# Two graph layers over an 8192 x 8192 adjacency matrix: column sum made once per column, double tiles placed between single ones, VectorE's sums handed out one by one

## The chip, the cores and the metric

The kernel runs on one core of one Trainium2 chip, in one launch. The metric is the device time in microseconds. Engines: TensorE (PE in the profile, PEld for its weight loads), VectorE (DVE), ScalarE (ACT), GpSimd (POOL), SyncE (SP), which issues all transfers. Everything is float32.

## The reference

```
def _ggc(x, adj, W, wih, whh, bih, bhh):
    m = adj @ (x @ W)
    gi = m @ wih.T + bih
    gh = x @ whh.T + bhh
    i_r, i_z, i_n = jnp.split(gi, 3, axis=-1)
    h_r, h_z, h_n = jnp.split(gh, 3, axis=-1)
    r = jax.nn.sigmoid(i_r + h_r)
    z = jax.nn.sigmoid(i_z + h_z)
    n = jnp.tanh(i_n + r * h_n)
    return (1.0 - z) * n + z * x

h = jnp.maximum(_layernorm(x, axis=-1), 0.0)
h1 = jax.nn.relu(_ggc(h, adj, W1, wih1, whh1, bih1, bhh1))
return x + jax.nn.relu(_ggc(h1, adj, W2, wih2, whh2, bih2, bhh2))
```

x is 8192 x 64 and adj is 8192 x 8192 (256 MB). The two layers need two products adj @ features; the second needs h1, which the first makes.

## The kernel before

adj is cut into 16 x 16 tiles of 512 x 512 (1 MiB each), laid out so that a tile (i, j) holds block i's messages from block j. The program runs over rows t = 0 to 15, then a row 16 and a closing part (`LAST`). In row t it makes the first layer's messages of block t, and as soon as a column's h1 is known, a tile can serve the second layer as well. There are five ways in which a tile is used:

- *one* (single): first layer only, for columns j from t + 3 on (`ahead_product`, four matmuls of 128 x 512 with 64 columns of weights into the PSUM bank `up`).
- *two* (single): second layer only, a tile loaded again later (`late_products`, into a bank `late`, which VectorE then adds to `acc2`, line 615).
- *both* (double): for j < t, where h of column j and h1 of column j are both there, one load serves both layers. The four quarters of the tile (A) and of the columns (B: b11 and b21 from h1, b12 and b22 from h) are multiplied in Strassen's way with seven products (line 381) into the banks `low`. VectorE makes four sums of the tile's quarters for it (`block_sums`, lines 625 to 629), GpSimd four terms of the columns (`column_terms`, lines 315 to 320). Both buffers (`sums`, `terms`) hold two doubles, so the sums and terms of a double wait for the double two before it.
- *fore*: 12 tiles of rows 1 to 3, used full width.
- *held*: the three tiles next to the diagonal stay in `hold`, serve the first layer at the row's end and the second one a row later (*due* tiles, at place 6 of a row).

Three short tables set the order: `TURN[t]` lists the tiles of a row that come through the ring of seven 1 MiB buffers, `GATES_AT`, `TURN_AT` and `DUE_AT` say before which place of the next row the gate products, the transpose of h1 and the due tiles stand. Before the change a row lists first its singles and then all its doubles. Row 12, for instance, is one *one*, eight *two* and ten *both*. SyncE issues the loads in the same order; a load waits until the tile seven places ahead of it in the ring is used.

All engines take their work in program order. TensorE waits in a double for the last term before its ninth instruction (`terms_ready`), then for the second sum (`s1_ready`) and the fourth (`s4_ready`). VectorE makes the sums of a double two places ahead of TensorE (`LEAD`). GpSimd makes the terms as early as buffers allow.

At the end of a row the second message part is joined (`join_low`, lines 638 to 657), then `messages` (lines 666 and 668) writes the input of the gate products, which stand before the third tile of the next row. Rows 11 to 15 (`FORE_ROWS`) have early parts from the *fore* tiles, so their joining is longer.

Of the kernel before, what the change touches and what calls it, by code (L numbers as in the profile page):

```python
# [5 lines left out]
def adjacency_gru_two_layers(nc: bass.Bass, adj: bass.AP, x: bass.AP, x_feat: bass.AP, consts: bass.AP, out: bass.AP):  # L6
# [3 lines left out]
    N, D = 8192, 64  # L10
    P = 128
# [47 lines left out]

    CATS = 3  # L60

    LEAD = 2

    GATES_AT, TURN_AT, DUE_AT = 2, 5, 6

# [20 lines left out]
    FORE_ROWS = sorted({tile[0] for tile in EARLY})  # L86


    TURN = []
    for t in range(NB + 1):  # L90
        single = [("one", t, j) for j in ahead(t)] + [("two", i, j) for i, j in AGAIN[t]]
        double = [("both", t, j) for j in range(t if t < NB else 0) if (t, j) not in EARLY]
        cut = len(single)
        order, free = single[:cut], single[cut:]
        for k, tile in enumerate(double):
            upto = len(free) if k + 1 == len(double) else round((k + 0.5) * len(free) / len(double))
            taken = len(order) - cut - k
# [26 lines left out]
    doubles = [(i, j) for t in range(NB) for kind, i, j in TURN[t] if kind == "both"]  # L124
    double_at = {tile: m for m, tile in enumerate(doubles)}

    def fores_before(t):

        return max([group[tile] + 1 for tile in EARLY if tile[0] == t], default=0)
# [6 lines left out]
    with ctx:  # L136
# [16 lines left out]
        terms = sb("terms", [P, 2, 4, 2, D])  # L153
        joint = sb("joint", [P, HB])
        shared = sb("shared", [P, HB])
        left_m = sb("left_m", [P, BLK])
# [63 lines left out]
        bias_ready = sem("bias_ready")  # L220
        tile_done = sem("tile_done")
        terms_ready = sem("terms_ready")
        s1_ready = sem("s1_ready")
        s4_ready = sem("s4_ready")
        right_moved = sem("right_moved")
        shared_ready = sem("shared_ready")
# [64 lines left out]
        @block.gpsimd  # L291
        def _(pool):
            class Chain:
                n = 0

            def count(ins):
                Chain.n += 1
                ins.then_inc(pool_step, 1)
                return Chain.n

            def cat_state(q, row):

                if q >= 2:
                    pool.wait_ge(n_done, cat_freed(q))
                pool.tensor_copy(cat_of(q)[LO, 0:HB], hs[LO, row, :]).then_inc(cat_lo, 1)

            def column_terms(t, j):

                m = double_at[t, j]
                t1, t2, t3, t4 = (terms[:, m % 2, k] for k in range(4))  # L310
                b11, b12, b21, b22 = y[:, j, 0:2, Y2], y[:, j, 0:2, Y1], y[:, j, 2:4, Y2], y[:, j, 2:4, Y1]
                pool.wait_ge(h1_kept, j + 1)
# [12 lines left out]

            pool.memset(eps[:, :], EPS).then_inc(eps_set, 1)
            pool.memset(acc2[:, 0, :], 0.0).then_inc(zeroed, 1)
            for k, (b0, b1) in enumerate(PIECES):
                pool.wait_ge(h0_ready, k + 1)
                pool.tensor_copy(x_tok[:, b0 * C:b1 * C, :], y[:, b0:b1, :, Y1].rearrange("p b c d -> p (b c) d"))\  # L330
                    .then_inc(h0_flat, 1)

            for t in FORE_ROWS:
                pool.memset(acc2[:, t, :], 0.0).then_inc(zeroed, 1)
            pool.wait_ge(h0_kept, NB)
            for t in range(NB):
# [12 lines left out]
        def _(pe):  # L349
# [20 lines left out]
            def both_product(t, j):  # L370
# [6 lines left out]
                t1, t2, t3, t4 = (terms[:, m % 2, k] for k in range(4))  # L377
                b11, b21, b22 = y[:, j, 0:2, Y2], y[:, j, 2:4, Y2], y[:, j, 2:4, Y1]
# [213 lines left out]
        def _(dve):  # L592
# [24 lines left out]
            def block_sums(t, j):  # L617
# [4 lines left out]
                dve.wait_ge(ring_in[n % RING], 16 * (n // RING + 1))  # L622
                if m >= 2:
                    dve.wait_ge(tile_done, number[(1,) + doubles[m - 2]])
                at = count(dve.tensor_tensor(s3, a11, a21, ALU.subtract))  # L625
                dve.tensor_tensor(a21, a21, a22, ALU.add).then_inc(s1_ready, 1)  # L626
                dve.wait_ge(dve_step, at)
                step(dve.tensor_tensor(s2, a22, s3, ALU.subtract))  # L628
                dve.tensor_tensor(s4, a12, s2, ALU.subtract).then_inc(s4_ready, 1)  # L629

            def join_low(t):


                fore = t in FORE_ROWS
                part2 = acc2[:, t, :]
                dve.wait_ge(tile_done, number[1, t, t - 1])
# [3 lines left out]
                if not fore:  # L640
                    dve.tensor_tensor(part2[:, S_PART], joint[:, :], low[1][:, S_PART], ALU.subtract)
                    dve.tensor_copy(part2[:, N_PART], low[0][:, N_PART])
                dve.wait_ge(shared_moved, t)
                dve.tensor_tensor(left_m[HI, N_PART], low[1][HI, N_PART], shared[HI, :], ALU.add)
                ins = dve.tensor_tensor(left_m[HI, S_PART], joint[HI, :], shared[HI, :], ALU.add)
                if not fore:
                    ins.then_inc(low_kept, 1)
                else:

                    step(ins)  # L650
                    dve.wait_ge(late_added, fores_before(t))
                    step(dve.tensor_tensor(left_m[HI, :], left_m[HI, :], part2[HI, :], ALU.add))
# [4 lines left out]
                    dve.tensor_tensor(part2[LO, N_PART], low[0][LO, N_PART], part2[LO, N_PART], ALU.add)                        .then_inc(low_kept, 1)  # L657

            def messages(t):
                dst = cat_of(t)[HI, :]  # L660
# [1 line left out]
                if t >= 2:  # L662
                    dve.wait_ge(n_done, cat_freed(t))
                if t >= 1:
                    dve.wait_ge(low_kept, t)
# [139 lines left out]
```

## Time and profile before

| | |
|---|---|
| median of 3 runs | 968.44 us (968.39 to 968.97) |
| the profiled execution | 967.18 us, span 965.1 us, granted clock 0.996 |
| TensorE busy | 923.9 us (96%) |
| VectorE busy | 606.8 us (63%) |
| GpSimd busy | 352.5 us (37%) |
| ScalarE busy | 110.2 us (11%) |
| moved by DMA | 371.64 MB, mean 385 GB/s |

Times are in microseconds unless marked ns. A busy time is a sum of instruction lengths without overlap; matmuls are pipelined and their ends are modelled, so TensorE's pace is better read from the starts of its instructions in the timeline. Each float32 matmul shows as two records: a single tile is 8 records, a double 28. In a timeline a row gives the start, the length, engine, line, operation, what it writes and reads, how many records are merged, and in brackets the idle time before it with what ended it. `L381` is line 381 of the kernel.

### The profile page before, as it was taken

Reading aid. Unit: us, or ns where it says so; the run is one execution under the profiler, and the core shown is the slowest. Engines: PE = TensorE matmul, PEld = TensorE weight load, DVE = VectorE, ACT = ScalarE, POOL = GpSimd, SP = SyncE. Lnnn points to the kernel's source line nnn. Section 1 sums busy time; section 2 is a strip of 40 time slices with the busy share of each in tenths; the row PEclk is TensorE's granted clock in tenths of the full one; section 3 lists DMA queues with packets and bytes.
Section 4 is the critical chain, followed back from the end, with each engine's and each line's share of the span. In section 5 each row is a group of like instructions: output and inputs, shape, how many; then the busy total and the mean of one; then the engine's idle time right before and its main releaser. Section 6 shows DMA issues by size and latency. Waiting matters only on the chain.

```text
span 965.1 us, 14663 instructions
## 1 busy us (share of the span) xinstructions
PE 923.9 (96%) x5876; PEld 411.1 (43%) x5876; DVE 606.8 (63%) x939; ACT 110.2 (11%) x238; POOL 352.5 (37%) x497
## 2 busy tenths in 40 slices
PE   5899999999999999999999999999999999999996
PEld 1233334344353535353544535445354453553332
DVE  5311324255273738394866949769598795985887
ACT  3220101010101010101000010000100001002553
POOL 1210100114141517172543916539255492671100
PEclk9999999999999999999999999999999999999998
DMA  9999999999999999999999999999999899999992
GB/s 362 421 421 421 421 421 421 421 421 420 421 421 419 415 401 408 396 401 379 390 392 358 421 368 369 391 369 407 359 380 387 346 387 324 352 344 422 372 376 76
DMA packets 53636, 371.64 MB, mean 385 GB/s; under 512 B 5952, under 2 KB 8128, under 8 KB 8896
## 3 DMA queue, kind: packets, MB, share of 16 engines
q1 hardware_dynamic: 53568, 370.70, 95.7%
q8 instruction: 46, 0.75, 0.3%
q14 instruction: 22, 0.18, 0.0%
HBM read 368.58 MB, written 2.10 MB: 384 GB/s over the span
## 4 chain that ended last, share of the span: by engine, by line
PE 62%; POOL 26%; DMA 8%; issue 2%; DVE 1%; SPq 0%; POOLq 0%; ACT 0%; DVEq 0%
PE late L353 24%; PE up L353 20%; PE low L381 9%; DMA ring<-adj_tiles 8%; POOL terms L318 7%; POOL terms L316 7%; POOL terms L315 7%; POOL terms L320 5%; PE late L404 4%; PE hr_ps L430 1%; PE hr_ps L427 1%; PE iz_ps L427 1%; PE up L427 1%; PE hr_ps L448 0%; PE up L430 0%
## 5 line engine op out<-in xcount | busy, mean ns | idle before, releaser
L381 PE MATMUL low<-sums,terms 128*64 128x256 f32 x864 | 203.4, 379 | 0.0
L615 DVE TENSOR_TENSOR acc<-late,acc 128x512 f32<-128x512 f32 x136 | 93.8, 690 | 169.9 <-PE late L353 120.8
L353 PE MATMUL up<-ring,y 128*64 128x512 f32 x728 | 169.6, 603 | 16.0 <-DVE y L706 8.1
L381 PE MATMUL low<-ring,terms 128*64 128x256 f32 x864 | 160.8, 387 | 12.0 <-POOL terms L320 12.0
L353 PE MATMUL late<-ring,y 128*64 128x512 f32 x728 | 165.2, 596 | 0.0
L315 POOL TENSOR_TENSOR terms<-y 128x128 f32<-128x128 f32 x108 | 80.9, 749 | 175.5 <-PE low L381 172.6
L381 PEld LDWEIGHTS low<-sums,terms 128*64 128x64 f32 x864 | 118.4, 137 | 31.2
L324 POOL TENSOR_SCALAR hs<-mix_first 128x256 f32<-128x256 f32 x16 | 13.5, 844 | 303.1 <-DVE mix_first L722 303.1
L381 PEld LDWEIGHTS low<-ring,terms 128*64 128x64 f32 x864 | 83.9, 136 | 78.3 <-POOL terms L320 41.6
L381 PE MATMUL low<-ring,y 128*64 128x256 f32 x864 | 111.6, 379 | 0.0
L381 PE MATMUL low<-sums,y 128*64 128x256 f32 x432 | 110.9, 379 | 0.0
L353 PEld LDWEIGHTS up<-ring,y 128*64 128x64 f32 x728 | 49.6, 137 | 112.7 <-issue 92.4
L625 DVE TENSOR_TENSOR sums<-ring 128x512 f32<-128x512 f32 x108 | 90.9, 842 | 9.0 <-PE low L381 7.3
L626 DVE TENSOR_TENSOR ring<-ring 128x512 f32<-128x512 f32 x108 | 94.5, 875 | 0.0
L628 DVE TENSOR_TENSOR sums<-ring,sums 128x512 f32<-128x512 f32 x108 | 94.5, 875 | 0.0
L353 PEld LDWEIGHTS late<-ring,y 128*64 128x64 f32 x728 | 49.9, 137 | 97.2 <-issue 96.4
L629 DVE TENSOR_TENSOR sums<-ring,sums 128x512 f32<-128x512 f32 x108 | 85.6, 793 | 3.7
L316 POOL TENSOR_TENSOR terms<-y 128x128 f32<-128x128 f32 x108 | 84.9, 786 | 0.0
L318 POOL TENSOR_TENSOR terms<-y,terms 128x128 f32<-128x128 f32 x108 | 84.9, 786 | 0.0
L353 PE MATMUL late<-hold,y 128*64 128x512 f32 x360 | 80.6, 593 | 0.6 <-DVE acc L615 0.6
L353 PE MATMUL up<-hold,y 128*64 128x512 f32 x360 | 80.4, 593 | 0.5 <-DMA hold<-adj_tiles 0.5
L320 POOL TENSOR_TENSOR terms<-terms,y 128x128 f32<-128x128 f32 x108 | 75.5, 699 | 8.5
(107 smaller groups left out, 686.5 us busy)
## 6 DMA issues: line engine op xcount, KB each, us to landing
ring<-adj_tiles SPq DMA_DIRECT2D x302, 1024.0 KB, 10.2
hold<-adj_tiles SPq DMA_DIRECT2D x45, 1024.0 KB, 13.1
hold<-x_feat SPq DMA_DIRECT2D x2, 1024.0 KB, 10.1
out_feat<-hold SPq DMA_DIRECT2D x16, 128.0 KB, 5.8
hs<-x_tok SPq DMA_DIRECT2D x3, 384.0 KB, 14.3
cst<-consts SPq DMA_DIRECT2D x1, 518.0 KB, 6.8
hs<-x_tok SPq DMA_DIRECT2D x1, 512.0 KB, 11.8
hs<-x_tok SPq DMA_DIRECT2D x1, 256.0 KB, 5.8
```

What stands on the lines that cost most here:

```text
L315: at = count(pool.tensor_tensor(t1, b12, b11, ALU.subtract))
L316: pool.tensor_tensor(t3, b22, b12, ALU.subtract)
L318: at = count(pool.tensor_tensor(t2, b22, t1, ALU.subtract))
L320: pool.tensor_tensor(t4, t2, b21, ALU.subtract).then_inc(terms_ready, 1)
L353: last = pe.matmul(acc[half, :], st[:, c, cols], tile[:, c, :], start=first and c < 2, stop=True, skip_group_check=True)
L381: return pe.matmul(low[bank][half, part], st, moving, start=first, stop=True, skip_group_check=True)
L404: last = pe.matmul(late[g % 2][:, :], y[:, j, c, :], tile[:, c, :], start=c == 0, stop=True, skip_group_check=True)
L615: dve.tensor_tensor(acc2[:, row, :], late[g % 2][:, :], acc2[:, row, :], ALU.add).then_inc(late_added, 1)
L625: at = count(dve.tensor_tensor(s3, a11, a21, ALU.subtract))
L626: dve.tensor_tensor(a21, a21, a22, ALU.add).then_inc(s1_ready, 1)
L628: step(dve.tensor_tensor(s2, a22, s3, ALU.subtract))
L629: dve.tensor_tensor(s4, a12, s2, ALU.subtract).then_inc(s4_ready, 1)
```

## The change

T2 = b22 - b12 + b11 of a column does not depend on the row. GpSimd now makes it once per column, in the place of b12 in `y`, when the column's h1 is there (`column_sum`), and each double needs two GpSimd operations: t3 = T2 - b11 and t4 = T2 - b21 in one of 128 x 256 that reads T2 twice, and t1 = b22 - T2 in one of 128 x 128. From row 4 on, the first six singles of a row stand first and the other ones are spread between the doubles. VectorE's four sums become separate steps (`block_sum`) that a table (`SUMS_AT`) hands out over the places, two at a single and three at a double, unless the next place needs them; between the due tiles' additions one each. `join_low` is cut in two, and its second half stands behind `messages`.

```diff
-    LEAD = 2
+    AHEAD = 2
+    ROOM = {"one": 2, "two": 2, "fore": 3, "both": 3}
...
-        cut = len(single)
+        cut = len(single) if t < 4 else min(DUE_AT, len(single))
...
+        for n, (kind, i, j) in enumerate(TURN[t]):
+            room = ROOM[kind] + (len(due(t)) if n == DUE_AT else 0)
+            while steps:
+                p, k = steps[0]
+                at = places.index(p)
+                if p > n + 1 and (room <= 0 or p > n + AHEAD or at >= 2 and places[at - 2] >= n):
+                    break
+                SUMS_AT[t][n].append((TURN[t][p][1:], k))
+                room -= 1
+                del steps[0]
...
+            def column_sum(j):
+                b11, b12, b22 = y[:, j, 0:2, Y2], y[:, j, 0:2, Y1], y[:, j, 2:4, Y1]
+                pool.wait_ge(h1_kept, j + 1)
+                pool.wait_ge(tile_done, max(n for (layer, i, col), n in number.items() if layer == 1 and col == j
+                                            and (i <= j or (i, j) in EARLY)))
+                step(pool.tensor_tensor(b12, b12, b11, ALU.subtract))
+                step(pool.tensor_tensor(b12, b22, b12, ALU.subtract))
...
-                at = count(pool.tensor_tensor(t1, b12, b11, ALU.subtract))
-                pool.tensor_tensor(t3, b22, b12, ALU.subtract)
-                pool.wait_ge(pool_step, at)
-                at = count(pool.tensor_tensor(t2, b22, t1, ALU.subtract))
-                pool.wait_ge(pool_step, at)
-                pool.tensor_tensor(t4, t2, b21, ALU.subtract).then_inc(terms_ready, 1)
+                pool.tensor_tensor(terms[:, m % 2, 1:3], t2.unsqueeze(1).to_broadcast([P, 2, 2, D]),
+                                   y[:, j, :, Y2].rearrange("p (g u) d -> p g u d", g=2), ALU.subtract)
+                pool.tensor_tensor(terms[:, m % 2, 0], b22, t2, ALU.subtract).then_inc(terms_ready, 1)
...
             for t in range(NB):
                 if t >= 1:
                     keep_state(t - 1)
+                    column_sum(t - 1)
...
+            def block_sum(t, j, k):
+                if k == 0:
+                    dve.wait_ge(ring_in[n % RING], 16 * (n // RING + 1))
+                    if m >= 2:
+                        dve.wait_ge(tile_done, number[(1,) + doubles[m - 2]])
+                    dve.tensor_tensor(s3, a11, a21, ALU.subtract).then_inc(s3_ready, 1)
+                elif k == 1:
+                    dve.tensor_tensor(a21, a21, a22, ALU.add).then_inc(s1_ready, 1)
+                elif k == 2:
+                    dve.wait_ge(s3_ready, m + 1)
+                    dve.tensor_tensor(s2, a22, s3, ALU.subtract).then_inc(s2_ready, 1)
+                else:
+                    dve.wait_ge(s2_ready, m + 1)
+                    dve.tensor_tensor(s4, a12, s2, ALU.subtract).then_inc(s4_ready, 1)
...
             for t in range(NB + 1):
                 if t >= 1:
                     messages(t - 1)
+                if t >= 2:
+                    join_second(t - 1)
                 for n, (kind, i, j) in enumerate(TURN[t]):
                     first_layer(n, t)
+                    place = SUMS_AT[t][n]
                     if n == DUE_AT and t < NB:
                         for r in due(t):
                             add_late(r, [t - 1])
-                    for kind2, i2, j2 in TURN[t][n + LEAD:n + LEAD + 1]:
-                        if kind2 == "both":
-                            block_sums(i2, j2)
+                            for tile, k in place[:1]:
+                                block_sum(*tile, k)
+                            place = place[1:]
+                    for tile, k in place:
+                        block_sum(*tile, k)
                     if kind in ("two", "fore"):
                         add_late(i, [j])
                 if 1 <= t < NB:
-                    join_low(t)
+                    join_messages(t)
```

GpSimd's instructions at the start of row 7, the terms of its first two doubles, in the kernel before:

```order
L315 TENSOR_TENSOR terms<-y 128x128 [waits tile_done,h1_kept]
L316 TENSOR_TENSOR terms<-y 128x128
L318 TENSOR_TENSOR terms<-y,terms 128x128 [waits pool_step]
L320 TENSOR_TENSOR terms<-terms,y 128x128 [waits pool_step]
L315 TENSOR_TENSOR terms<-y 128x128 [waits tile_done,h1_kept]
L316 TENSOR_TENSOR terms<-y 128x128
L318 TENSOR_TENSOR terms<-y,terms 128x128 [waits pool_step]
L320 TENSOR_TENSOR terms<-terms,y 128x128 [waits pool_step]
```

and in the changed one, where L337 and L338 are `column_sum` and each double is L346 and L348:

```order
L337 TENSOR_TENSOR y<-y 128x2x64 [waits tile_done,h1_kept]
L338 TENSOR_TENSOR y<-y 128x2x64 [waits pool_step]
L346 TENSOR_TENSOR terms<-y 128x256 [waits tile_done,pool_step]
L348 TENSOR_TENSOR terms<-y 128x128
L346 TENSOR_TENSOR terms<-y 128x256 [waits tile_done]
L348 TENSOR_TENSOR terms<-y 128x128
```

The four operations of a double became two; two new ones on `y` stand once in front of them and wait for h1 of the column before.

VectorE in row 7 from the due tiles' additions (L615) on, in the kernel before (L625 to L629 are a double's four sums):

```order
L615 TENSOR_TENSOR acc<-late,acc 128x512 x4
L625 TENSOR_TENSOR sums<-ring 128x512
L626 TENSOR_TENSOR ring<-ring 128x2x256
L628 TENSOR_TENSOR sums<-ring,sums 128x512
L629 TENSOR_TENSOR sums<-ring,sums 128x512
L615 TENSOR_TENSOR acc<-late,acc 128x512
L625 TENSOR_TENSOR sums<-ring 128x512
L626 TENSOR_TENSOR ring<-ring 128x2x256
L628 TENSOR_TENSOR sums<-ring,sums 128x512
L629 TENSOR_TENSOR sums<-ring,sums 128x512
L615 TENSOR_TENSOR acc<-late,acc 128x512
```

and in the changed one (L644 is the addition, L655, L657, L660 and L663 the four sums), from the first due tile on:

```order
L644 TENSOR_TENSOR acc<-late,acc 128x512
L655 TENSOR_TENSOR sums<-ring 128x512
L644 TENSOR_TENSOR acc<-late,acc 128x512
L657 TENSOR_TENSOR ring<-ring 128x2x256
L644 TENSOR_TENSOR acc<-late,acc 128x512
L660 TENSOR_TENSOR sums<-ring,sums 128x512
L663 TENSOR_TENSOR sums<-ring,sums 128x512
L655 TENSOR_TENSOR sums<-ring 128x512
L657 TENSOR_TENSOR ring<-ring 128x2x256
L644 TENSOR_TENSOR acc<-late,acc 128x512
L660 TENSOR_TENSOR sums<-ring,sums 128x512
L663 TENSOR_TENSOR sums<-ring,sums 128x512
```

An addition now stands between the sums of doubles, and the additions of the singles come later in the row.

VectorE from the end of row 15's joining to row 16's first additions, in the kernel before (L666 and L668 are `messages`):

```order
L645 TENSOR_TENSOR left_m<-joint,shared 64x256
L652 TENSOR_TENSOR left_m<-left_m,acc 64x512
L653 TENSOR_TENSOR joint<-joint,low 128x256
L654 TENSOR_TENSOR acc<-acc,joint 64x256
L655 COPY acc<-joint 64x256
L656 COPY acc<-low 64x256
L657 TENSOR_TENSOR acc<-low,acc 64x256
L666 TENSOR_TENSOR cat_pair<-up,left_m 64x512
L668 TENSOR_TENSOR cat_pair<-cat_pair,m_up 64x512
L615 TENSOR_TENSOR acc<-late,acc 128x512 x2
```

and in the changed one (L698 and L700 are `messages`):

```order
L672 TENSOR_TENSOR left_m<-joint,shared 64x256
L676 TENSOR_TENSOR left_m<-left_m,acc 64x512
L698 TENSOR_TENSOR cat_pair<-up,left_m 64x512
L700 TENSOR_TENSOR cat_pair<-cat_pair,m_up 64x512
L685 TENSOR_TENSOR joint<-joint,low 128x256
L686 TENSOR_TENSOR acc<-acc,joint 64x256
L687 COPY acc<-joint 64x256
L688 COPY acc<-low 64x256
L689 TENSOR_TENSOR acc<-low,acc 64x256
L644 TENSOR_TENSOR acc<-late,acc 128x512 x2
```

The five operations from `joint<-joint,low` on moved behind the two of `messages`, and stand before the additions still.

## Rows read from the trace of the kernel before

**Rows 1.** Page part 4, the chain that ended last, shares by engine
```profile
PE 62%; POOL 26%; DMA 8%; issue 2%; DVE 1%; SPq 0%; POOLq 0%; ACT 0%; DVEq 0%
```

**Rows 2.** TensorE's waits, whole span: total us, times, longest us
```profile
PE low L381 <- POOL terms L320: 12.0, 57, 0.2
```

**Rows 3.** TensorE's waits, 350 to 880 us
```profile
PE hr_ps L427 <- issue: 2.4, 2, 2.1
...
PE late L353 <- DVE acc L615: 0.6, 1, 0.6
```

**Rows 4.** Timeline of TensorE, row 9's doubles: start us, length us, instruction
```profile
466.38 1.03 PE L381 MATMUL low<-ring,y 128*64 128x256 f32 x8
...
467.25 0.81 PE L381 MATMUL low<-ring,terms 128*64 128x256 f32 x5
...
468.33 0.59 PE L381 MATMUL low<-sums,terms 128*64 128x256 f32 x2
...
469.41 1.03 PE L381 MATMUL low<-ring,y 128*64 128x256 f32 x8
...
478.51 1.03 PE L381 MATMUL low<-ring,y 128*64 128x256 f32 x8
...
481.95 1.03 PE L381 MATMUL low<-ring,y 128*64 128x256 f32 x8
```

**Rows 5.** Timeline of GpSimd in row 9, late doubles
```profile
483.10 0.90 POOL L315 TENSOR_TENSOR terms<-y 128x128 f32<-128x128 f32 x1
...
483.96 0.91 POOL L316 TENSOR_TENSOR terms<-y 128x128 f32<-128x128 f32 x1
```

**Rows 6.** Timeline of VectorE in row 9, late doubles
```profile
484.47 0.94 DVE L626 TENSOR_TENSOR ring<-ring 128x512 f32<-128x512 f32 x1
...
485.34 0.94 DVE L628 TENSOR_TENSOR sums<-ring,sums 128x512 f32<-128x512 f32 x1
```

**Rows 7.** Timeline of GpSimd in row 3, VectorE not at sums
```profile
168.04 0.45 POOL L315 TENSOR_TENSOR terms<-y 128x128 f32<-128x128 f32 x1
...
168.45 0.45 POOL L316 TENSOR_TENSOR terms<-y 128x128 f32<-128x128 f32 x1
```

**Rows 8.** Timeline of VectorE in row 2, GpSimd at rest
```profile
144.41 0.69 DVE L626 TENSOR_TENSOR ring<-ring 128x512 f32<-128x512 f32 x1
...
145.01 0.69 DVE L628 TENSOR_TENSOR sums<-ring,sums 128x512 f32<-128x512 f32 x1
...
145.73 0.69 DVE L629 TENSOR_TENSOR sums<-ring,sums 128x512 f32<-128x512 f32 x1
```

**Rows 9.** Groups of GpSimd by shape: count, busy us, mean ns
```profile
L324 POOL TENSOR_SCALAR hs<-mix_first 128x256 f32<-128x256 f32 x16 | 13.5, 844 | 303.1 <-DVE mix_first L722 303.1
...
L330 POOL COPY hs<-y 128x512 f32<-128x512 f32 x1 | 0.6, 609 | 3.8 <-DVE y L706 3.8
```

**Rows 10.** Timeline of TensorE, two single tiles of row 12
```profile
622.31 1.89 PE L353 MATMUL up<-ring,y 128*64 128x512 f32 x8
...
624.03 1.89 PE L353 MATMUL late<-ring,y 128*64 128x512 f32 x8
```

**Rows 11.** Timeline of VectorE and TensorE, start of row 16
```profile
868.96 0.42 DVE L653 TENSOR_TENSOR joint<-joint,low 128x256 f32<-128x256 f32 x1
...
871.14 0.70 DVE L666 TENSOR_TENSOR cat_pair<-up,left_m 64x512 f32<-64x512 f32 x1
...
872.59 1.51 DVE L615 TENSOR_TENSOR acc<-late,acc 128x512 f32<-128x512 f32 x2
...
872.77 0.65 PE L427 MATMUL hr_ps<-cat_pair,cst 128*64 128x256 f32 x4 [2.06 <-issue]
...
874.38 1.94 PE L353 MATMUL late<-ring,y 128*64 128x512 f32 x8
```

**Rows 12.** Sums by stretch: us, engines' busy time, clock, DMA share, GB/s
```profile
250.00:300.00 50.00, 49.59 (x318) 21.32 (x316) 25.04 (x41) 4.88 (x11) 14.81 (x22) 1.00 1.01 421
...
800.00:850.00 50.00, 48.81 (x340) 23.34 (x338) 40.46 (x61) 3.53 (x8) 24.78 (x34) 1.00 0.92 352
```

More of the change, by code:

```diff
@@ L125, in adjacency_gru_two_layers @@
     double_at = {tile: m for m, tile in enumerate(doubles)}
+    SUMS_AT = []
+    for t in range(NB + 1):
+        places = [n for n, (kind, i, j) in enumerate(TURN[t]) if kind == "both"]
+        steps = [(p, k) for p in places for k in range(4)]
+        SUMS_AT.append([[] for _ in TURN[t]])
+        for n, (kind, i, j) in enumerate(TURN[t]):
[8 more added lines that the diff above has]
+                del steps[0]
     def fores_before(t):
@@ L152, in adjacency_gru_two_layers @@
         sums = sb("sums", [P, 2, 3, 2, HB])
-        terms = sb("terms", [P, 2, 4, 2, D])
+        terms = sb("terms", [P, 2, 3, 2, D])
         joint = sb("joint", [P, HB])
@@ L222, in adjacency_gru_two_layers @@
         terms_ready = sem("terms_ready")
+        s3_ready = sem("s3_ready")
         s1_ready = sem("s1_ready")
+        s2_ready = sem("s2_ready")
         s4_ready = sem("s4_ready")
@@ L294, in _, with step @@
                 n = 0
-            def count(ins):
+            def step(ins):
                 Chain.n += 1
                 ins.then_inc(pool_step, 1)
-                return Chain.n
+                pool.wait_ge(pool_step, Chain.n)
             def cat_state(q, row):
@@ L305, in cat_state @@
                 pool.tensor_copy(cat_of(q)[LO, 0:HB], hs[LO, row, :]).then_inc(cat_lo, 1)
+            def column_sum(j):
[5 more added lines that the diff above has]
+                step(pool.tensor_tensor(b12, b22, b12, ALU.subtract))
             def column_terms(t, j):
                 m = double_at[t, j]
-                t1, t2, t3, t4 = (terms[:, m % 2, k] for k in range(4))
-                b11, b12, b21, b22 = y[:, j, 0:2, Y2], y[:, j, 0:2, Y1], y[:, j, 2:4, Y2], y[:, j, 2:4, Y1]
-                pool.wait_ge(h1_kept, j + 1)
+                t2, b22 = y[:, j, 0:2, Y1], y[:, j, 2:4, Y1]
                 if m >= 2:
                     pool.wait_ge(tile_done, number[(1,) + doubles[m - 2]])
-                at = count(pool.tensor_tensor(t1, b12, b11, ALU.subtract))
-                pool.tensor_tensor(t3, b22, b12, ALU.subtract)
-                pool.wait_ge(pool_step, at)
-                at = count(pool.tensor_tensor(t2, b22, t1, ALU.subtract))
-                pool.wait_ge(pool_step, at)
-                pool.tensor_tensor(t4, t2, b21, ALU.subtract).then_inc(terms_ready, 1)
+                pool.tensor_tensor(terms[:, m % 2, 1:3], t2.unsqueeze(1).to_broadcast([P, 2, 2, D]),
+                                   y[:, j, :, Y2].rearrange("p (g u) d -> p g u d", g=2), ALU.subtract)
+                pool.tensor_tensor(terms[:, m % 2, 0], b22, t2, ALU.subtract).then_inc(terms_ready, 1)
             def keep_state(t):
@@ L376, in both_product @@
                 s3, s2, s4 = (sums[:, m % 2, k] for k in range(3))
-                t1, t2, t3, t4 = (terms[:, m % 2, k] for k in range(4))
-                b11, b21, b22 = y[:, j, 0:2, Y2], y[:, j, 2:4, Y2], y[:, j, 2:4, Y1]
+                t1, t3, t4 = (terms[:, m % 2, k] for k in range(3))
+                b11, t2, b21, b22 = y[:, j, 0:2, Y2], y[:, j, 0:2, Y1], y[:, j, 2:4, Y2], y[:, j, 2:4, Y1]
                 def product(bank, half, part, st, moving, first=False):
@@ L615, in add_late @@
                 dve.tensor_tensor(acc2[:, row, :], late[g % 2][:, :], acc2[:, row, :], ALU.add).then_inc(late_added, 1)
-            def block_sums(t, j):
+            def block_sum(t, j, k):
                 m, n = double_at[t, j], passing[1, t, j]
@@ L621, in block_sums, with join_messages @@
                 s3, s2, s4 = (sums[:, m % 2, k] for k in range(3))
[L622 to L636, printed above, removed]
+                if k == 0:
[11 more added lines that the diff above has]
+                    dve.tensor_tensor(s4, a12, s2, ALU.subtract).then_inc(s4_ready, 1)
+            def join_messages(t):
                 dve.wait_ge(right_moved, t)
@@ L639, in join_low, with join_second @@
                 dve.tensor_tensor(shared[LO, :], low[1][LO, N_PART], joint[LO, :], ALU.add).then_inc(shared_ready, 1)
-                if not fore:
-                    dve.tensor_tensor(part2[:, S_PART], joint[:, :], low[1][:, S_PART], ALU.subtract)
-                    dve.tensor_copy(part2[:, N_PART], low[0][:, N_PART])
                 dve.wait_ge(shared_moved, t)
                 dve.tensor_tensor(left_m[HI, N_PART], low[1][HI, N_PART], shared[HI, :], ALU.add)
-                ins = dve.tensor_tensor(left_m[HI, S_PART], joint[HI, :], shared[HI, :], ALU.add)
-                if not fore:
-                    ins.then_inc(low_kept, 1)
-                else:
-                    step(ins)
-                    dve.wait_ge(late_added, fores_before(t))
-                    step(dve.tensor_tensor(left_m[HI, :], left_m[HI, :], part2[HI, :], ALU.add))
+                step(dve.tensor_tensor(left_m[HI, S_PART], joint[HI, :], shared[HI, :], ALU.add))
+                if t in FORE_ROWS:
+                    dve.wait_ge(late_added, fores_before(t))
+                    step(dve.tensor_tensor(left_m[HI, :], left_m[HI, :], acc2[HI, t, :], ALU.add))
+            def join_second(t):
+                part2 = acc2[:, t, :]
+                if t not in FORE_ROWS:
+                    dve.tensor_tensor(part2[:, S_PART], joint[:, :], low[1][:, S_PART], ALU.subtract)
+                    dve.tensor_copy(part2[:, N_PART], low[0][:, N_PART]).then_inc(low_kept, 1)
+                else:
                     step(dve.tensor_tensor(joint[:, :], joint[:, :], low[1][:, S_PART], ALU.subtract))
@@ L656, in join_low @@
                     dve.tensor_copy(part2[HI, N_PART], low[0][HI, N_PART])
-                    dve.tensor_tensor(part2[LO, N_PART], low[0][LO, N_PART], part2[LO, N_PART], ALU.add)                        .then_inc(low_kept, 1)
+                    dve.tensor_tensor(part2[LO, N_PART], low[0][LO, N_PART], part2[LO, N_PART], ALU.add)\
+                        .then_inc(low_kept, 1)
             def messages(t):
@@ L664, in messages @@
                 if t >= 1:
-                    dve.wait_ge(low_kept, t)
                     step(dve.tensor_tensor(dst, up[t % 2][HI, :], left_m[HI, :], ALU.add))
```

## The prediction

> **What bounds the kernel now.** I read the chain of waits first: TensorE holds 62% of it, GpSimd 26%, the DMA 8% [rows 1]. So TensorE sets the end, and for a quarter of the span GpSimd sets TensorE. The waits say where: TensorE stood 57 times in front of a double tile for GpSimd's last term (L320) [rows 2], and between 350 and 880 us it waited for nothing else but two late gate products (2.4 us) and one addition (0.6) [rows 3]. No transfer is in that list.
>
> The timeline of TensorE gives the price. In row 9 the first doubles start 3.02 us apart (466.38 to 469.41), the later ones 3.45 (478.51 to 481.95) [rows 4]. Nothing in a double changed but the wait, so 0.43 us is lost in each late one. Counted by such starts over the trace, 57 doubles take 3.45: 2 in row 5, 3 in rows 6 and 7, 4 in row 8, 5 in row 9, 6 in each of rows 10 to 13, 8 in rows 14 and 15. That is the 57 of the waits.
>
> Why 3.45? GpSimd starts an operation every 0.86 us there and VectorE too, four of each per double [rows 5, 6]: 4 x 0.863 = 3.45. Alone, GpSimd starts one every 0.41 [rows 7] and VectorE every 0.60, with 0.72 where a sum needs the one just before [rows 8]. So one of GpSimd's operations and one of VectorE's take turns, and each GpSimd operation costs VectorE 0.86 - 0.60 = 0.26. GpSimd is the one that TensorE meets, because its terms are wanted 0.87 us into a double, while VectorE's last two sums are wanted only 1.95 us into it [rows 4].
>
> **The change part by part.** *Four operations per double become two.* The column's T2 is made once per row (two operations of 128x128). Per double there remain one 128x128 and one 128x256 operation, call it A. No row shows A. From below, it holds VectorE up no longer than its smaller neighbour, 0.26. From above: the 128x256 operation with one input (L324) takes 0.844 [rows 9]; with two inputs twice that, 1.69, which is 1.24 above the 0.45 of a 128x128 one [rows 7], so 1.50. Nearest is the copy that reads as many elements as A (512 per partition): 0.609 [rows 9], 0.16 above 0.45. I take 0.26 + 0.16 = 0.42.
>
> GpSimd then needs about 0.45 + 0.61 = 1.1 us per double alone and under 2 with VectorE in its way. A double's terms may start when the double two before it ends, 3.02 + 0.87 = 3.89 us ahead of need. The wait for L320 goes.
>
> *What is late next is VectorE.* Its four sums per double now take 4 x 0.60 + 0.12 + 0.26 + 0.42 = 3.20 us, against TensorE's 3.02. The sums too may start when the double two before ends, and the last is wanted 3.02 + 1.95 = 4.97 later. That leaves 4.97 - 3.20 = 1.77 in hand, and a run of doubles eats 0.18 each. The longest run is six (rows 14 and 15): 1.1. No wait.
>
> The singles between the doubles help. TensorE takes 1.72 for one [rows 10], VectorE adds it in 0.75 (two took 1.51 [rows 11]): 0.97 to catch up. Behind VectorE's wait for a single stand three sums of the double after next, since the next one's are already made by the order of the change: 0.75 + 3 x 0.60 + 0.68 = 3.2, wanted 4.97 later. The wait costs nothing; without that cover, see the third rival.
>
> So every double should take 3.02: 57 x 0.43 = 24.5, and 0.8 more in doubles that lost 0.02 to 0.11 where the wait began. **25.3 us.**
>
> *Column sum at the row's start.* GpSimd now waits for the row's h1 before its first terms: two column operations and two term operations, 2 us alone, 3.9 with all four in turns with VectorE. TensorE has three due tiles (3 x 1.72) and 0.87 to do meanwhile, 6.0. In rows 1 to 3 the wait is for an early tile, with two singles and 0.87 behind it, 4.3. Both hide it; uncovered it would be up to 4 us in each of 15 rows.
>
> *Joining split, second half after the messages.* At the end of row 15 the second half fills 868.96 to 871.14 and the messages start only then; the gate products follow at 872.77 [rows 11]. Now the messages start 2.18 earlier, which takes away the 2.1 of waiting there and the 0.3 at the row before [rows 3]. But the same five operations then stand before VectorE's additions. In row 16 the addition of the first single still ends near 873.3 (872.59 + 0.75), and TensorE's third single wants it. Gate products last 1.6 (872.77 to 874.38 [rows 11]), so it could go at 872.2 and waits 1.1. Net 1.0 there. In rows 13 to 15 one or two held tiles more (1.72 each) stand in front and hide it. Row 15's start, and row 14's due tiles, where four sums stood before an addition (the 0.6 wait [rows 3], 0.8 in the starts), give 0.5 + 0.8. **2.3 us.**
>
> *Transfers.* The order of tiles changes within a row, not their number. A row of 10 doubles loads 22 tiles of 1.05 MB; at the 421 GB/s of the first third [rows 12] that is 22 x 2.49 = 54.8 us, against 58.1 of TensorE at 3.02 (60.7 now). Rows 14 and 15: 49.8 and 52.3 against 56 and 59. The 352 GB/s late in the run [rows 12] is then a queue that waits for free buffers, not a limit. From row 5 on each row leaves 1 to 7 us, so nothing is added.
>
> Sum: 25.3 + 2.3 = 27.6, less 0.4 for small waits among the new neighbours (an estimate, about one wait of 0.03 per row), 27.2. The profiled execution took 967.18 (span 965.1); that gives 940.0. The median of the timed runs was 968.44, 1.26 more, so **941.2**.
>
> **Rivals.** *VectorE takes the place of GpSimd.* For a period x, a row with d doubles and s singles among them waits (d - 2)(x - 3.02) - 0.97 s - (4.97 - x). At x = 3.45 only rows 14 and 15 wait, 2 us: 943. If VectorE stood for the whole of each GpSimd operation, 0.45 and 0.61, x would be 2.52 + 1.06 = 3.58: rows 10 to 13 0.2 each, 14 and 15 together 5.0, so some 6 us: 947. For it: 3.20 is above 3.02 already. Against: the rows give 0.26, not 0.45, for one operation in turns.
>
> The Trainium skill, "SBUF — State Buffer", section "SBUF: two separate sides", says that the port pair which the two engines share is locked for a whole instruction and the loser fully blocks. By that rule x is 3.58 at worst and the time 947; this trace agrees that they exclude each other (0.60 becomes 0.86), and shows 0.26 as the price of one.
>
> *Slower: A is the new bound.* If A costs like L324 twice, x = 4 x 0.60 + 0.12 + 0.26 + 1.50 = 4.28. Rows 10 to 13 then wait 6.5 each, 14 and 15 about 10 each, 7 to 9 together 12: some 58 us, 999. It decides from x = 3.9 on, where the waits reach 27 us: A of about 1.3 us alone. For it: L324 has the same 256 elements and no faster relative. Against: the copy of 512 elements in 0.609.
>
> *VectorE's queue.* Sums that stand behind the wait for a single come late. 27 second-layer singles now stand among the doubles of rows 5 to 15; at 0.43 each (a late double of before) it is 12 us: 953. For it: VectorE takes its work in order. Against: the 1.7 us in hand.
>
> *Transfers bind.* If 352 to 395 GB/s were what the memory gives in the later rows, a tile took up to 2.98 and row 15's 21 tiles 62.6: rows 10 to 15 would keep their times, and only some 7 us of the gain be left: 961. Against: TensorE never waited for one there [rows 3].
>
> *It does not do what it says*: with as many turns as before the period stays, and the spread alone gives nothing: 967.
>
> **How the numbers follow.** Forecast 0.73 (939 to 944), VectorE bound 0.10 (943 to 950), its queue 0.07 (953), transfers 0.03 (961), no effect 0.02 (967), slower 0.05 (over 970). The range 939 to 950 holds the first two, a little over 8 in 10. Below 939 would need more than every wait that I found. A change of under 0.2% is what these runs cannot tell from none; faster is 0.73 + 0.10 + 0.07 + 0.03 = 0.93, same 0.02, slower 0.05.
>
> **What the profile after would show.** Starts of doubles 3.02 apart to the end of each row; no wait of TensorE for a GpSimd term; GpSimd busy at least 100 us less; VectorE's second and third sum still near 0.69 where GpSimd rests; gate products of row 16 without the 2.1 wait. A under 0.7 alone confirms its term; A over 1.3, or TensorE waiting for VectorE's sums in rows 10 to 13, or ring tiles in its list of waits, proves me wrong.

## The result, and the profile of the changed kernel

The changed kernel takes 939.08 us (median of 4 runs, 938.94 to 939.99) against 968.41 for the kernel before: ratio 0.970, 95% interval [0.969, 0.972], 29.3 us less. Forecast were 941.2, in a range of 939 to 950; the measured time lies at its lower edge. The profiled execution took 939.09 (span 937.0), 28.1 less than the one of before.

| | before | after |
|---|---|---|
| TensorE busy | 923.9 us (96%) | 910.4 us (97%) |
| VectorE busy | 606.8 us (63%) | 610.2 us (65%) |
| GpSimd busy | 352.5 us (37%) | 237.6 us (25%) |
| DMA mean | 385 GB/s | 397 GB/s |

The chain that ended last (part 4 of the page, shares by engine) no longer names GpSimd, where [rows 1] gave it 26%:

```profile
PE 89%; DMA 8%; DVE 1%; issue 1%; SPq 0%; ACT 0%; DVEq 0%
```

TensorE's waits over the whole span (total us, times, longest us) hold neither GpSimd nor VectorE's sums. [rows 2] had 57 waits for GpSimd:

```profile
PE up L382 <- DVE y L738: 8.1, 1, 8.1
PE up L382 <- DMA ring<-adj_tiles: 7.3, 16, 1.4
PE up L456 <- issue: 1.9, 1, 1.9
PE late L382 <- DVE acc L644: 0.8, 1, 0.8
PE hr_ps L471 <- ACT cst L587: 0.6, 1, 0.6
PE up L382 <- DMA hold<-adj_tiles: 0.5, 3, 0.2
```

What is left are the start (8.1), transfers in the first rows (7.3), the last gate products (1.9) and one addition (0.8). On the timeline of TensorE in row 9, which answers to [rows 4], doubles start 3.02 us apart with a single of 1.72 between them:

```profile
463.59 1.03 PE L410 MATMUL low<-ring,y 128*64 128x256 f32 x8
...
466.61 1.03 PE L410 MATMUL low<-ring,y 128*64 128x256 f32 x8
...
469.63 1.89 PE L382 MATMUL late<-ring,y 128*64 128x512 f32 x8
471.35 1.03 PE L410 MATMUL low<-ring,y 128*64 128x256 f32 x8
...
474.37 1.03 PE L410 MATMUL low<-ring,y 128*64 128x256 f32 x8
...
477.39 1.03 PE L410 MATMUL low<-ring,y 128*64 128x256 f32 x8
```

By the same starts (from the start of one tile to the start of the next) all 108 doubles of the run take 3.02, where 57 took 3.45. GpSimd a few doubles on, two operations per double and then rest (compare [rows 5]):

```profile
474.63 0.73 POOL L346 TENSOR_TENSOR terms<-y 128x256 f32<-128x256 f32 x1 [2.85 <-PE low L410]
475.32 0.91 POOL L348 TENSOR_TENSOR terms<-y 128x128 f32<-128x128 f32 x1
477.66 1.03 POOL L346 TENSOR_TENSOR terms<-y 128x256 f32<-128x256 f32 x1 [1.43 <-PE low L410]
478.64 0.90 POOL L348 TENSOR_TENSOR terms<-y 128x128 f32<-128x128 f32 x1
```

The 128x256 operation is A of the prediction. Where VectorE makes no sums, as at the start of row 12, it takes 0.69 from its start to the next one:

```profile
623.58 0.73 POOL L346 TENSOR_TENSOR terms<-y 128x256 f32<-128x256 f32 x1
624.27 0.46 POOL L348 TENSOR_TENSOR terms<-y 128x128 f32<-128x128 f32 x1
```

VectorE in row 9, one double's four sums and the next (compare [rows 6, 8]):

```profile
474.66 1.25 DVE L655 TENSOR_TENSOR sums<-ring 128x512 f32<-128x512 f32 x1 [0.47 <-PE low L410]
475.83 0.94 DVE L657 TENSOR_TENSOR ring<-ring 128x512 f32<-128x512 f32 x1
476.69 0.68 DVE L660 TENSOR_TENSOR sums<-ring,sums 128x512 f32<-128x512 f32 x1
477.40 0.69 DVE L663 TENSOR_TENSOR sums<-ring,sums 128x512 f32<-128x512 f32 x1
478.01 1.22 DVE L655 TENSOR_TENSOR sums<-ring 128x512 f32<-128x512 f32 x1
```

The sum that meets the 128x256 operation takes 1.17 us to the next start (474.66 to 475.83), the one that meets the 128x128 operation 0.86, the others 0.71 and 0.61: 3.35 for this double. That is more than TensorE's 3.02, and still TensorE does not wait: the singles let VectorE catch up (the runs without the spread, below, show the wait).

Row 16 answers to [rows 11], first on VectorE:

```profile
842.44 0.69 DVE L698 TENSOR_TENSOR cat_pair<-up,left_m 64x512 f32<-64x512 f32 x1
...
843.88 0.42 DVE L685 TENSOR_TENSOR joint<-joint,low 128x256 f32<-128x256 f32 x1
...
845.86 1.50 DVE L644 TENSOR_TENSOR acc<-late,acc 128x512 f32<-128x512 f32 x2
```

and on TensorE in the same stretch:

```profile
844.10 0.65 PE L456 MATMUL hr_ps<-cat_pair,cst 128*64 128x256 f32 x4
...
846.59 3.65 PE L382 MATMUL late<-ring,y 128*64 128x512 f32 x16 [0.81 <-DVE acc L644]
```

The messages (842.44) now stand in front of the five operations of the second half (843.88 on), the gate products no longer wait, and the third single waits 0.8 for the addition behind those five.

Where the 28.1 us of the profiled executions come from, by starts of tiles: 25.3 in the doubles, 0.9 at row 14's due tiles, 0.5 at row 15's gate products, 1.3 in row 16, 0.3 in the last gate products, less 0.2 in the first rows. The 0.3 is not the change's: these products ran at a granted clock of 0.86 before (955 to 958 us) and of 1.00 after (928 to 930 us).

### The profile page after: what moved, and what is told of

Its sections match the earlier page's. It is cut to its first block, busy times and chain, and to the rows that moved or that the text cites. A ratio compares the mean times of both kernels' runs of the same rounds, so it can differ in the third digit from the quotient of the medians.

```text
span 937.0 us, 14384 instructions
## 1 busy us (share of the span) xinstructions
PE 910.4 (97%) x5876; PEld 418.2 (45%) x5876; DVE 610.2 (65%) x939; ACT 110.4 (12%) x238; POOL 237.6 (25%) x311
## 4 chain that ended last, share of the span: by engine, by line
PE 89%; DMA 8%; DVE 1%; issue 1%; SPq 0%; ACT 0%; DVEq 0%
PE low L410 35%; PE late L382 25%; PE up L382 20%; DMA ring<-adj_tiles 8%; PE late L433 5%; PE hr_ps L459 1%; PE hr_ps L456 1%; PE iz_ps L456 1%; PE up L456 1%; PE hr_ps L477 1%; PE up L459 0%; SPq L284 0%; SPq L280 0%; DVE sums L710 0%; DVE sums L721 0%
## 5 line engine op out<-in xcount | busy, mean ns | idle before, releaser
L644 DVE TENSOR_TENSOR acc<-late,acc 128x512 f32<-128x512 f32 x136 | 93.5, 688 | 106.5 <-PE late L382 56.1
L346 POOL TENSOR_TENSOR terms<-y 128x256 f32<-128x256 f32 x108 | 92.5, 857 | 191.1 <-PE low L410 189.9
L655 DVE TENSOR_TENSOR sums<-ring 128x512 f32<-128x512 f32 x108 | 112.9, 1045 | 35.9 <-PE low L410 22.2
L410 PEld LDWEIGHTS low<-ring,terms 128*64 128x64 f32 x864 | 90.2, 137 | 46.7
L410 PE MATMUL low<-sums,terms 128*64 128x256 f32 x432 | 110.9, 379 | 0.0
L663 DVE TENSOR_TENSOR sums<-ring,sums 128x512 f32<-128x512 f32 x108 | 87.9, 814 | 3.7
L657 DVE TENSOR_TENSOR ring<-ring 128x512 f32<-128x512 f32 x108 | 88.7, 821 | 0.0
L348 POOL TENSOR_TENSOR terms<-y 128x128 f32<-128x128 f32 x108 | 87.8, 813 | 0.0
L410 PEld LDWEIGHTS low<-ring,y 128*64 128x64 f32 x864 | 62.1, 137 | 51.6 <-issue 27.4
L660 DVE TENSOR_TENSOR sums<-ring,sums 128x512 f32<-128x512 f32 x108 | 77.2, 715 | 0.0
L410 PEld LDWEIGHTS low<-sums,y 128*64 128x64 f32 x864 | 62.1, 137 | 31.2
L571 ACT ACTIVATE joint<-low 128x256 f32<-128x256 f32 x15 | 5.8, 384 | 540.9 <-PE low L410 540.9
```

Source lines behind the costliest of these rows:

```text
L346: pool.tensor_tensor(terms[:, m % 2, 1:3], t2.unsqueeze(1).to_broadcast([P, 2, 2, D]), y[:, j, :, Y2].rearrange("p (g u) d -> p g u d", g= ...
L348: pool.tensor_tensor(terms[:, m % 2, 0], b22, t2, ALU.subtract).then_inc(terms_ready, 1)
L655: dve.tensor_tensor(s3, a11, a21, ALU.subtract).then_inc(s3_ready, 1)
L660: dve.tensor_tensor(s2, a22, s3, ALU.subtract).then_inc(s2_ready, 1)
```

## Experiments

The change has four parts: GpSimd's two operations, the spread of the doubles, VectorE's sums one by one, and the cut joining. Each was done alone and, but for the joining, undone alone. Times stand beside those of the kernel before in the same job.

**GpSimd's part alone** (`column_sum` and the new `column_terms` in the kernel before, all else as it was).

> The kernel before with only GpSimd's part of the change: column sum once per column, two term operations per double; order of tiles and VectorE's blocks of four sums as before. In the changed kernel VectorE's four sums take 1.17 + 0.86 + 0.72 + 0.61 = 3.36 us per double (466.90 to 470.26). Theory 'VectorE is next, and the spread singles give it time': with all doubles in one block a row with d doubles waits (d - 2) x 0.34 - 1.61, in sum some 9 us over rows 7 to 15, so 968.4 - 25.3 + 9 = 952 us, starts of late doubles 3.36 apart, and TensorE's wait is for VectorE's sums. Rival 'GpSimd alone was the bound': all doubles 3.02 apart, 943 us.

946.38 us against 967.6: ratio 0.978 [0.976, 0.979], 21 us less. Between the two theories, and nearer to the second. No wait for GpSimd is left; from 350 to 880 us TensorE's matmuls wait for VectorE's sums instead:

```profile
PE low L387 <- DVE sums L635: 1.6, 7, 0.2
```

The starts show one late double in each of rows 9 to 13 (3.46) and two in rows 14 and 15; with some losses of 0.03 beside them 4.1 us in all, not 9. VectorE does become the next bound in a block of doubles, but the forecast's rule prices it at more than double. Its period is not the fixed 3.36 that I put in: in row 10 its rounds of four sums take 3.86, 3.20, 3.20, 3.22, 3.46 and 2.94 us (522.62 to 542.50). In a round of 3.20 the sum that meets A takes 1.02:

```profile
528.66 1.10 DVE L635 TENSOR_TENSOR sums<-ring,sums 128x512 f32<-128x512 f32 x1
529.68 0.94 DVE L631 TENSOR_TENSOR sums<-ring 128x512 f32<-128x512 f32 x1
```

**The spread alone.**

```diff
-        cut = len(single)
+        cut = len(single) if t < 4 else min(DUE_AT, len(single))
```

> The kernel before with only the doubles spread between the singles from row 4 on; GpSimd's four operations per double and VectorE's blocks of four sums as before. Theory 'the prediction': GpSimd's turns stay 3.45 us per double, the spread gives nothing, 967 us. Rival 'slack': a single among the doubles gives GpSimd 1.72 us in which it makes no terms, a run of doubles has 3.89 - 3.45 = 0.43 in hand before it waits, so only runs of six wait (0.86 us in rows 14 and 15): nearly all of the 25 us come from this part alone too, 943 to 947 us, starts of doubles 3.02 apart in rows 5 to 13.

970.21 against 967.6: ratio 1.0025 [1.0014, 1.0035], 2.6 us more. "Slack" was right on the doubles: their loss falls from 25.3 us to 5.9, with GpSimd's four operations unchanged. The time came back elsewhere. Row 12 on TensorE (the three due tiles):

```profile
633.90 1.94 PE L353 MATMUL late<-hold,y 128*64 128x512 f32 x8 [1.06 <-DVE acc L615]
637.67 3.65 PE L353 MATMUL late<-hold,y 128*64 128x512 f32 x16 [1.83 <-DVE acc L615]
```

and VectorE's sums there:

```profile
629.88 0.69 DVE L625 TENSOR_TENSOR sums<-ring 128x512 f32<-128x512 f32 x1
...
633.08 0.68 DVE L615 TENSOR_TENSOR acc<-late,acc 128x512 f32<-128x512 f32 x1
633.68 0.75 DVE L625 TENSOR_TENSOR sums<-ring 128x512 f32<-128x512 f32 x1
...
636.94 1.50 DVE L615 TENSOR_TENSOR acc<-late,acc 128x512 f32<-128x512 f32 x2
```

With the first doubles at places 6 and 7, the blocks of four sums that VectorE makes two places ahead (629.88 to 633.08, 633.68 to 636.94) fall just in front of the additions of the fifth and sixth single. A due tile needs those additions, as its bank must be free, and waits 1.06 and then 1.83 in the rows shown. By starts, rows 9 to 15 lose some 3.3 us each so, 23 in all. 25.3 - 5.9 - 23, and the 0.9 at row 14's due tiles that the kernel before loses too, come to a loss of 2.7, near the 2.6 measured.

**VectorE's part undone** in the changed kernel: blocks of four sums again, two places ahead, in front of the additions.

```diff
-        steps = [(p, k) for p in places for k in range(4)]
...
+        SUMS_AT.append([[(TURN[t][n + 2][1:], k) for k in range(4) if n + 2 in places] for n in range(len(TURN[t]))])
...
-                            for tile, k in place[:1]:
-                                block_sum(*tile, k)
-                            place = place[1:]
```

> The changed kernel with VectorE's sums in blocks of four, two places ahead of TensorE and in front of the additions, as in the kernel before; GpSimd's two operations, the spread and the cut joining stay. Theory 'a block of sums in front of an addition holds TensorE's due tiles up': as with the spread alone (1.0 to 1.7 us before the sixth single and 2.05 before the due tiles, in each of rows 9 to 15), somewhat less because GpSimd is in the way less: 10 to 20 us over the changed kernel, 949 to 959 us, with TensorE's wait on VectorE's additions. Rival 'with two operations the order of the sums does not matter': 939 us.

964.72 against 968.02: ratio 0.997 [0.996, 0.998], and 939.56 for the changed kernel in the same job. 25 us above it, more than expected. Every double takes 3.02, so GpSimd's and the spread's work is whole, and nearly all of it is lost at the due tiles, on TensorE's timeline in row 12:

```profile
631.42 1.94 PE L371 MATMUL late<-hold,y 128*64 128x512 f32 x8 [0.54 <-DVE acc L633]
635.84 3.65 PE L371 MATMUL late<-hold,y 128*64 128x512 f32 x16 [2.49 <-DVE acc L633]
```

and in its waits from 350 to 880 us (rows 9 to 15, and 0.8 in row 16 that the changed kernel has too):

```profile
PE late L371 <- DVE acc L633: 20.3, 13, 2.5
```

The second block in front of an addition is here the dearer one (1.07, 0.86, 1.24 and 0.75 us for its sums), since it meets the terms of the row's first two doubles on GpSimd (631.06 to 634.64).

By starts these waits make 22.5 of the 25.3 us by which its profiled execution is longer than the changed kernel's. Another 1.7 are slow matmuls behind the wait of row 15, and 1.4 are slow last gate products. Both ran at a lower granted clock, which was 0.66 behind that wait:

```profile
818.00:823.00 5.00, 5.00 (x16) 1.54 (x18) 1.38 (x2) 0.00 (x0) 0.00 (x0) 0.66 0.49 208
```

**VectorE's part alone** in the kernel before.

> The kernel before with VectorE's sums handed out one by one and nothing else: doubles still in one block, GpSimd's four operations, joining in one piece. Theory 'this part only repairs what the spread does to the additions': GpSimd still binds at 3.45 us in 57 doubles, and only the 0.8 us at row 14's due tiles goes: 967.3 against 968.1. Rival 'it gains by itself': a change of more than 5 us.

968.52 against 968.06: ratio 1.0011 [1.0001, 1.0021]. No gain: row 14's 0.8 us went, and the fourth double of rows 7 to 13 became 0.25 dearer. This part only repairs what the spread does to the additions.

**GpSimd's part undone** in the changed kernel (four operations per double, no column sum).

> The changed kernel with GpSimd's part undone: four term operations per double as before, no column sum; the spread, VectorE's single sums and the cut joining stay. Theory 'slack': only runs of six doubles wait for GpSimd, some 1 to 3 us in rows 14 and 15, 940 to 942 us. Theory 'the prediction' (GpSimd's 3.45 us per double bind whatever the order): 939 + 25 = 964 us.

945.26 against 968.11: ratio 0.977 [0.975, 0.978]. "Slack" fits best, though it costs 6 us more than the changed kernel and not 1 to 3: the doubles lose 5.9 by their starts, most of it in rows 14 and 15 (2.4 and 1.6), where a run of six stands. In its profile, which is 1.2 us above its median, the due tiles of rows 10, 12, 13 and 14 lose another 2.2 to VectorE's additions. My prediction's sentence that GpSimd's turns bind whatever the order would have given 964, and falls.

**The spread undone** in the changed kernel.

> The changed kernel with the spread undone: all singles first, then all doubles; GpSimd's two operations, VectorE's single sums and the cut joining stay. Theory 'VectorE is next': late doubles of rows 9 to 15 start 3.36 us apart, some 9 us, 948 us. Rival 'VectorE's period does not bind': 939 us.

945.05 against 968.11: ratio 0.977 [0.975, 0.978]. Doubles lose 6.0 us by their starts, nearly all in rows 8 to 15, and the wait is VectorE's, from 350 to 880 us:

```profile
PE low L410 <- DVE sums L663: 1.8, 8, 0.2
```

**The joining alone.**

> The kernel before with only the joining cut in two, its second half behind the messages. Expected: row 15's 0.5 us and in row 16 2.2 less 0.9 (as the changed kernel shows: 0.00 and 0.93 waited), 1.8 us in all: 966.6 us. Rival: hidden by the doubles' waits, no change, 968.4 us.

965.21 against 967.6: ratio 0.9969 [0.9957, 0.9981]. By starts 0.5 in row 15 and 1.3 in row 16, as expected; the other half us lies within the interval.

**Each term operation twice** in the changed kernel:

```diff
+        spare = sb("spare", [P, 2, 3, 2, D])
...
+                pool.tensor_tensor(spare[:, m % 2, 1:3], t2.unsqueeze(1).to_broadcast([P, 2, 2, D]),
+                                   y[:, j, :, Y2].rearrange("p (g u) d -> p g u d", g=2), ALU.subtract)
+                pool.tensor_tensor(spare[:, m % 2, 0], b22, t2, ALU.subtract)
```

> The changed kernel with each of GpSimd's two term operations made twice, the second time into the place that is used, the first into a spare one. GpSimd alone would need about 2.3 us per double. Theory 'turns': VectorE's sums take 4 x 0.60 + 0.12 + 2 x 0.26 + 2 x 0.57 = 4.18 us per double, so with the prediction's rule (d - 2)(4.18 - 3.02) - 0.97 s - (4.97 - 4.18) rows 7 to 15 wait some 50 us: 985 to 992 us, above the kernel before. Rival 'each engine for itself' (2.3 is below 3.02, VectorE's sums 2.53): 939 us.

963.4 against 968.11: ratio 0.995 [0.994, 0.997], 24 us above the changed kernel. "Turns" is right in kind and wrong in size. GpSimd and VectorE in row 14:

```profile
763.48 1.17 POOL L347 TENSOR_TENSOR spare<-y 128x256 f32<-128x256 f32 x1
764.62 0.90 POOL L349 TENSOR_TENSOR spare<-y 128x128 f32<-128x128 f32 x1
765.48 1.18 POOL L350 TENSOR_TENSOR terms<-y 128x256 f32<-128x256 f32 x1
766.62 0.90 POOL L352 TENSOR_TENSOR terms<-y 128x128 f32<-128x128 f32 x1
767.48 1.18 POOL L347 TENSOR_TENSOR spare<-y 128x256 f32<-128x256 f32 x1
```

```profile
763.99 1.22 DVE L659 TENSOR_TENSOR sums<-ring 128x512 f32<-128x512 f32 x1
765.12 0.94 DVE L661 TENSOR_TENSOR ring<-ring 128x512 f32<-128x512 f32 x1
765.99 1.22 DVE L664 TENSOR_TENSOR sums<-ring,sums 128x512 f32<-128x512 f32 x1
767.24 0.82 DVE L667 TENSOR_TENSOR sums<-ring,sums 128x512 f32<-128x512 f32 x1
767.99 1.22 DVE L659 TENSOR_TENSOR sums<-ring 128x512 f32<-128x512 f32 x1
```

Both engines go round in 4.00 us per double. TensorE waits for both, for GpSimd's terms the more (350 to 880 us):

```profile
PE low L414 <- POOL terms L352: 9.4, 23, 0.8
PE low L414 <- DVE sums L667: 2.2, 13, 0.2
```

Alone GpSimd would need 2.2 (2 x 0.69 + 2 x 0.41) and VectorE about 2.5 (four at 0.60 to 0.72), so neither by itself would hold up TensorE's 3.02. The rule of the forecast gives 36 us for rows 7 to 15 at a period of 4.00; the starts show 21.5 there, 10.9 of them in the runs of rows 14 and 15 (5.8 and 5.1) and 1.8 in each of rows 9 to 13. Another 4.1 are lost in the doubles of rows 1 and 3, which the rule leaves at nothing.

**Row 15's second joining behind the first additions of row 16**, in the changed kernel:

```diff
-                if t >= 2:
+                if 2 <= t < NB:
                     join_second(t - 1)
...
+                    if t == NB and n == 1:
+                        join_second(t - 1)
```

> The changed kernel, with the second half of row 15's joining behind VectorE's first two additions of row 16 in place of in front of them. Theory 'in row 16 TensorE's third single waits 0.9 us for an addition that the five operations hold up': the wait goes, 0.9 us less than the changed kernel's 939.1, so 938.2. Rival 'VectorE's candidate is then late and gives it back at the transpose': 939.1.

It was run twice, the second time beside the changed kernel unaltered:

> The kernel with row 15's second joining behind the first two additions of row 16, again, beside the changed kernel. In its first profile the 0.93 us wait of row 16 was gone, but the last gate products ran at a granted clock of 0.52 and took 1.1 us longer (930.0 to 927.15 against 929.9 to 928.12); its times lay near 938.0 and near 939.1. Theory 'a gain of 0.9, and a coin toss of 1.1 in the last gate products': median 0.5 to 1 us below the changed kernel's, lowest 937.9. Rival 'given back': same median.

> The changed kernel unaltered, timed again beside the two below on one chip, so that they can be compared with it: 939 us.

938.47 at first, then 938.64 (938.07 to 939.35) against 939.56 (938.52 to 939.87): ratios to the kernel before 0.9696 [0.9684, 0.9709] and 0.9703 [0.9691, 0.9716]. The intervals overlap, so a gain of 0.9 is likely and not shown. That the wait went is shown: in both its profiles the third single follows the gate products at once, here in the first. Both profiles also have slower last gate products, of which the last section tells.

```profile
844.04 0.63 PE L456 MATMUL hr_ps<-cat_pair,cst 128*64 128x256 f32 x4
...
845.63 4.94 PE L382 MATMUL late<-ring,y 128*64 128x512 f32 x22
```

## Why the prediction was right, and where not

*GpSimd's last term is what TensorE waits for, 57 x 0.43.* Right: no such wait is left, and the doubles gave 25.3 us, as forecast.

*A costs VectorE 0.42.* This term was mis-sized, and it isn't one price. Where A and a sum start together it is 1.17 - 0.60 = 0.57, inside the bounds and above the value taken, and VectorE's period is 3.35; in the 3.20 rounds of GpSimd's part alone it is 1.02 - 0.60 = 0.42. That the forecast's 3.20 turns up there is luck: it came from a copy of another shape. A alone took 0.69 from start to start (0.73 as recorded), about the 0.7 that was to confirm the term, so that sign could not show the error. The 0.26 of the small operation held (0.86). The whole-instruction lock of the Trainium skill's page "SBUF — State Buffer" (section "SBUF: two separate sides") fits in that they take turns; the 3.58 that the prediction worked out from it was not reached in the 3.35 of the changed kernel.

*VectorE has 1.77 in hand and singles to catch up.* Right for the kernel as it is: no wait for sums. With the singles taken from between the doubles it does wait, 6.0 us. One reading behind the 1.77 is wrong the other way: the last two sums are wanted 2.16 us into a double and not 1.95, since the two records at 468.33 in [rows 4] begin with one that still uses the first sum; the product with the fourth sum starts at 468.55. That is 0.21 more in hand.

*The wait behind a single costs nothing.* Right, but only by the part that I priced least. I took VectorE's new order as given and valued it at the 0.8 of row 14. With blocks of four it is 25 us, twice the 12 of the third rival (VectorE's queue), and by another way: not the sums come late but the additions behind them. The first double now stands at the due tiles' place, so the sums for it would stand in front of the additions that the due tiles need.

*"The spread alone gives nothing".* This step failed. The reason was wrong, though the time was near: the spread takes 19 us off the doubles, because a single gives GpSimd 1.72 us without terms, and gives them back in the additions. The two remedies for the doubles overlap: in the doubles GpSimd's part leaves 4 to 6 us of the 25 without the spread, the spread leaves 6 without GpSimd's part, both leave none. So the 25.3 came out as forecast, but it is not GpSimd's part alone that gives it.

*Joining, 2.3.* The starts give 0.5 at row 15, 0.9 at row 14's due tiles and 1.3 in row 16, so 2.7; row 16's wait was 0.9 for the forecast 1.1. *Transfers add nothing*: right, TensorE's waits for them are those of the first rows still, while the mean rate went up from 385 to 397 GB/s.

*The rivals' rule* (d - 2)(x - 3.02) - 0.97 s - (4.97 - x) overpriced all three kernels that tried it: 9 for 4.1 (GpSimd's part alone) and 6.0 (the spread undone), 36 for 21.5 (each operation twice, with the measured 4.00). It counts every double's deficit in full and takes the period x as fixed. The starts show that without the spread the last double of a row does not wait, that in the doubled kernel the first behind a single does not, and that x moves between 2.94 and 3.86 within a row. How much each of these makes up was not tried.

The total was 2 us too high: joining 0.4, the 0.4 allowed for small waits, which did not come, and the executions of before, whose profile lay 1.2 below their median where that of the changed kernel lay at it.

## What to carry to other kernels

Read the pace of an engine from starts, with and without its neighbour, and find for each supplier how long before need it may begin; a period above the consumer's hurts only in runs longer than that lead. When tiles are put in another order, follow every engine that works in program order: a block of work that was harmless at one place stands in front of a small addition at the next, and there took back all that the order had gained. Test parts alone and undone alone; here the sum of the parts alone (21, -3, 0, 2) says little of the whole (29).

## What the runs showed of the hardware

Two engines that each fit within a period can miss it together: with doubled term operations GpSimd would need 2.2 us alone and VectorE 2.5, and together they took 4.00, in turns.

The price of two engines' operations that meet depends on how they meet. The same 128x256 operation on GpSimd (0.69 alone) cost VectorE 0.57 where both started together, and 0.42 in the rounds of 3.20, where the sum started 0.36 us after it (528.30 and 528.66).

The last gate products come after 1.9 us without matmuls. In the changed kernel's first profile they ran at TensorE's upper level (2.4 GHz, a granted clock of 1.00):

```profile
928.00:930.00 2.00, 1.68 (x16) 0.78 (x16) 1.61 (x4) 0.64 (x2) 0.00 (x0) 1.00 0.01 4
```

In the first profile of the kernel with row 15's joining moved they ran for the most part at the lower level (1.2 GHz):

```profile
927.00:930.00 3.00, 2.77 (x16) 1.06 (x16) 1.64 (x4) 0.52 (x2) 0.00 (x0) 0.58 0.14 48
```

The same 16 records took 1.68 us of TensorE there and 2.77 here. In the second profiles it was 1.68 (granted 1.00) and 2.42 (0.64), and in the kernel before 2.00 (0.86). This 1.1 us, taken or not, is a likely part of the spread between runs of one kernel, and larger than the gain of the last experiment. Both profiles of the moved joining have it and neither of the changed kernel; whether moving it brings this on was not tried.

With VectorE's sums in blocks of four the lower level came in mid-kernel: behind the wait of 2.49 us in row 15 two due tiles took 5.35 us, where those of row 12 took 3.65 behind a wait as long. The waits of 2.49 in rows 9 to 14 were not followed by it.
